# First stage of a spectral convolution: work by two ring slots instead of four, a second set of statistics, and a first product pair inside the transposes

## What was changed

Statistics, refills and first weight loads go by two slots. `cells` becomes two sets, one for each parity of the image, so `early` and its copy fall away; one `bn_stats` now takes two groups of two slots (the two groups interleaved element by element, in the even and odd cells), where it took one group of four slots. The steps of the previous image's statistics stand at other places between the measurements (after two slots 1, 3 and 4 of eight pairs), the second sum over partitions at `q` 4. The first pair of `along_w` of the next image is issued in parts between the transposes of `turn`, which now use banks 2 to 5; `turn` therefore waits for the spectrum copies that read banks 4 and 5.

```diff
--- before.py
+++ after.py
@@ -34,9 +34,7 @@
 DUOS = CHUNK // DUO
 XSLOTS = 8
 BANK = 512
-STATROWS = 64
-MACROS = R // STATROWS
-PER_MACRO = STATROWS // CHUNK
+PAIRED = CHUNKS // 2
 FILLS = C // 4
 GK = KW // 4
 BAND = 4
@@ -47,8 +45,10 @@
 PIECE = C // ROUNDS
 PAIRS = (0, 2, 1, 3)
 TAIL = 4
-TURN_BANKS = (0, 1, 2, 3)
-ROOT_AT, SPECTRUM_AT = 7, (11, 12, 13, 15)
+TURN_BANKS = (2, 3, 4, 5)
+SQUARES_AT, VAR_AT, SCALE_AT = 1, 3, 4
+TOTALS_AT = (1, 4)
+ROOT_AT, SPECTRUM_AT = 5, (11, 12, 13, 15)
 
 
 WAVES = 2 * MODE + 1
@@ -121,9 +121,7 @@
         w_quad = sb("w_quad", [P, 2, C])
         w_cur = sb("w_cur", [P, 2, 2, C])
         scale_quad = sb("scale_quad", [P, 2, N])
-        cells = sb("cells", [P, MACROS, GROUPS, 6])
-        early = sb("early", [P, GROUPS, 6])
-        spread = sb("spread", [P, MACROS, GROUPS, 2])
+        cells = sb("cells", [P, 2, PAIRED, GROUPS, 3])
         sums = sb("sums", [P, GROUPS])
         mean = sb("mean", [P, GROUPS])
         rstd = sb("rstd", [P, GROUPS])
@@ -241,19 +239,18 @@
                              ).then_inc(res_loaded, 16)
             sp.dma_start(bias[0:1, 0:C], res_b.rearrange("(a o) -> a o", a=1)).then_inc(res_loaded, 16)
 
-            def refill(n, macro):
-
-                sp.wait_ge(stats_done, CHUNKS * n + PER_MACRO * (macro + 1))
-                sp.wait_ge(fw_done, CHUNKS * n + PER_MACRO * (macro + 1))
-                for j in range(PER_MACRO):
-                    s = (macro % 2) * PER_MACRO + j
-                    load_duos(s, R // DUO * n + STATROWS // DUO * (macro + 2) + DUOS * j)
+            def refill(n, two):
+
+                sp.wait_ge(stats_done, CHUNKS * n + 2 * (two + 1))
+                sp.wait_ge(fw_done, CHUNKS * n + 2 * (two + 1))
+                for k in (2 * two, 2 * two + 1):
+                    load_duos(k % XSLOTS, DUOS * (CHUNKS * n + k + XSLOTS))
 
             for n in range(N - 1):
-                for macro in range(MACROS):
-                    refill(n, macro)
-            for macro in range(MACROS - 2):
-                refill(N - 1, macro)
+                for two in range(PAIRED):
+                    refill(n, two)
+            for two in range(PAIRED - XSLOTS // 2):
+                refill(N - 1, two)
 
 
             def load_weights(s, it):
@@ -264,11 +261,11 @@
                                  rows[:, ds(4 * it + s % 4, 1), part * GK // 2:(part + 1) * GK // 2, :]
                                  ).then_inc(w_loaded[s], 16)
 
-            for macro in range(2):
-                sp.wait_ge(stats_done, CHUNKS * (N - 1) + PER_MACRO * (MACROS - 1 + macro))
-                sp.wait_ge(fw_done, CHUNKS * (N - 1) + PER_MACRO * (MACROS - 1 + macro))
-                for s in range(4 * macro, 4 * macro + 4):
-                    load_weights(s, 0)
+            for s in range(0, XSLOTS, 2):
+                sp.wait_ge(stats_done, CHUNKS * N - XSLOTS + s + 2)
+                sp.wait_ge(fw_done, CHUNKS * N - XSLOTS + s + 2)
+                load_weights(s, 0)
+                load_weights(s + 1, 0)
             with sp.Fori(0, 7) as it:
                 for s in range(XSLOTS):
                     sp.wait_ge(mix_done, 4 + 8 * it + s + 1)
@@ -481,39 +478,39 @@
                 ins.then_inc(dve_step, 1)
                 dve.wait_ge(dve_step, STEPS * n + steps[0])
 
-            means = cells[:, :, :, 1:5:3]
-            moments = cells[:, :, :, 2:6:3]
-
-            def measure(n, macro, target):
-
-                for j in range(PER_MACRO):
-                    dve.wait_ge(x1_loaded[(macro % 2) * PER_MACRO + j], 32 * (2 * n + macro // 2 + 1))
-                s = (macro % 2) * PER_MACRO
-                rows = ring[:, s:s + PER_MACRO, :].rearrange("p s (h two c) -> p (s h) two c", two=2, c=C)
-                for g in range(GROUPS):
-                    ins = nc.vector.bn_stats(target[:, g, :], rows[:, :, :, 2 * g:2 * g + 2])
-                ins.then_inc(stats_done, PER_MACRO)
+            means = [cells[:, a, :, :, 1] for a in range(2)]
+            moments = [cells[:, a, :, :, 2] for a in range(2)]
+
+            def measure(n, two):
+
+                s = 2 * two % XSLOTS
+                for k in (2 * two, 2 * two + 1):
+                    dve.wait_ge(x1_loaded[k % XSLOTS], 32 * (2 * n + k // XSLOTS + 1))
+                rows = ring[:, s:s + 2, :].rearrange("p s (h c) -> p (s h) c", c=C)
+                for g in range(0, GROUPS, 2):
+                    ins = nc.vector.bn_stats(cells[:, n % 2, two, g:g + 2, :].rearrange("p e k -> p (e k)"),
+                                             rows[:, :, 2 * g:2 * g + 4].rearrange("p h (e c) -> p h c e", e=2))
+                ins.then_inc(stats_done, 2)
 
             def sum_means(n):
                 dve.wait_ge(stats_done, CHUNKS * (n + 1))
 
-                nc.vector.tensor_reduce(sums[:, :], means.rearrange("p m g s -> p g m s"), AX.XY, ALU.add
+                nc.vector.tensor_reduce(sums[:, :], means[n % 2].rearrange("p m g -> p g m"), AX.X, ALU.add
                                         ).then_inc(sums_ready, 1)
 
             def sum_squares(n):
                 steps[0] = 0
                 dve.wait_ge(totals_ready, 2 * n + 1)
                 step(n, nc.vector.tensor_scalar(mean[:, :], psum[:, 2, 0:GROUPS],
-                                                1.0 / (P * MACROS * 2), None, ALU.mult))
-
+                                                1.0 / (P * PAIRED), None, ALU.mult))
+
+                spread = means[n % 2]
                 step(n, nc.vector.tensor_tensor(
-                    spread[:, :, :, :], means,
-                    mean[:, :].rearrange("p (a g b) -> p a g b", a=1, b=1).to_broadcast([P, MACROS, GROUPS, 2]),
-                    ALU.subtract))
-                step(n, nc.vector.tensor_tensor(spread[:, :, :, :], spread[:, :, :, :], spread[:, :, :, :], ALU.mult))
-                step(n, nc.vector.scalar_tensor_tensor(spread[:, :, :, :], spread[:, :, :, :],
-                                                       float(STATROWS * 2), moments, ALU.mult, ALU.add))
-                nc.vector.tensor_reduce(sums[:, :], spread[:, :, :, :].rearrange("p m g s -> p g m s"), AX.XY, ALU.add
+                    spread, spread,
+                    mean[:, :].rearrange("p (a g) -> p a g", a=1).to_broadcast([P, PAIRED, GROUPS]), ALU.subtract))
+                step(n, nc.vector.tensor_tensor(spread, spread, spread, ALU.mult))
+                step(n, nc.vector.scalar_tensor_tensor(spread, spread, float(CHUNK * 8), moments[n % 2], ALU.mult, ALU.add))
+                nc.vector.tensor_reduce(sums[:, :], spread.rearrange("p m g -> p g m"), AX.X, ALU.add
                                         ).then_inc(sums_ready, 1)
 
             def find_var(n):
@@ -541,20 +538,19 @@
                                         ).then_inc(chan_ready, 1)
                 assert steps[0] == STEPS
 
-            for macro in range(MACROS):
-                measure(0, macro, cells[:, macro])
+            for two in range(PAIRED):
+                measure(0, two)
             for n in range(N - 1):
 
                 sum_means(n)
-                measure(n + 1, 0, early)
-                sum_squares(n)
-                dve.wait_ge(stats_done, CHUNKS * (n + 1) + PER_MACRO)
-                nc.vector.tensor_scalar(cells[:, 0, :, :], early[:, :, :], 1.0, None, ALU.mult)
-                measure(n + 1, 1, cells[:, 1])
-                find_var(n)
-                measure(n + 1, 2, cells[:, 2])
-                find_scale_of_image(n)
-                measure(n + 1, 3, cells[:, 3])
+                for two in range(PAIRED):
+                    measure(n + 1, two)
+                    if two == SQUARES_AT:
+                        sum_squares(n)
+                    elif two == VAR_AT:
+                        find_var(n)
+                    elif two == SCALE_AT:
+                        find_scale_of_image(n)
             sum_means(N - 1)
             sum_squares(N - 1)
             find_var(N - 1)
@@ -658,30 +654,39 @@
                 nc.tensor.matmul(psum[:, 2 + which, 0:GROUPS], ones[:, :], sums[:, :], start=True, stop=True
                                  ).then_inc(totals_ready, 1)
 
-            def along_w(n, two, turned_out=False):
-
-                if turned_out:
-                    pe.wait_ge(rows_h_copied, FILLS // 2 * n - 1)
+            def along_w_part(two, j, r):
+
+                rows = slice(C * r, C * (r + 1))
+                for g in range(2):
+                    ins = nc.tensor.matmul(
+                        psum[C * g:C * (g + 1), r, :], fw[rows, j, :],
+                        duo_slot[(2 * two + g) % XSLOTS][rows, :, C * j:C * (j + 1)],
+                        start=j == 0, stop=j == QUAD - 1)
+                if j == QUAD - 1:
+                    ins.then_inc(fw_done, 1)
+
+            def pair_loaded(n, two):
+
+                for k in (2 * two, 2 * two + 1):
+                    pe.wait_ge(x1_loaded[k % XSLOTS], 32 * (2 * n + k // XSLOTS + 1))
+
```

(33 more changed lines are left out.)

## What the kernel has to compute

```python
x_ft = jnp.fft.rfft2(xt, s=(r, r), norm='ortho')          # xt: group-normalised x, NCHW
out0 = jnp.einsum('nixy,xyio->noxy', x_ft[:, :, :m, :m], W0)
out1 = jnp.einsum('nixy,xyio->noxy', x_ft[:, :, r - m:, :m], W1)
...
y = jnp.fft.irfft2(out_ft, s=(r, r), norm='ortho')
return jax.nn.silu(y + res)                                # res = einsum(gn(x), res_w) + res_b
# and around it: x + layer(gn(x))
```

## The kernel as it stood

| what | value |
|---|---|
| median of 3 runs | 1482.58 us (1477.72 to 1482.6) |
| the profiled execution's own time | 1478.32 us |
| its span | 1476.5 us |
| mean granted TensorE clock | 0.961 |
| TensorE (PE) busy | 1283.5 us, 87% |
| VectorE (DVE) busy | 1098.4 us, 74% |
| ScalarE (ACT) busy | 589.9 us, 40% |
| HBM traffic | 330 GB/s over the span |

### Profiler output for the unedited kernel

The page is one execution under the profiler, slowest core; times in us unless marked ns, Lnnn a source line. Parts: engine busy times, 40 slices in busy tenths (PEclk is TensorE's granted clock), DMA queues, the critical chain, the costliest instruction groups (busy, mean ns, idle before and its releaser), DMA issues.

```text
span 1476.5 us, 56792 instructions
## 1 busy us (share of the span) xinstructions
PE 1283.5 (87%) x25666; PEld 846.8 (57%) x25666; DVE 1098.4 (74%) x2155; ACT 589.9 (40%) x844; POOL 115.2 (8%) x124
## 2 busy tenths in 40 slices
PE   5788889779787766764899999999999999999997
PEld 1334434334335766664666666666666666666664
DVE  4789888988885645442288788888878888888886
ACT  1324424423425544442444444444444444444332
POOL 0000000000002322222200101001010010000000
PEclk9999999999998999998999999999999999999999
DMA  9999999999995999996589999999999999999996
GB/s 315 328 308 324 308 322 306 318 291 293 321 290 190 335 363 364 360 368 213 174 315 362 368 378 351 397 363 370 378 346 395 364 369 384 364 354 359 368 370 254
DMA packets 349880, 491.02 MB, mean 333 GB/s; under 512 B 11562, under 2 KB 216394, under 8 KB 349642
## 3 DMA queue, kind: packets, MB, share of 16 engines
q1 hardware_dynamic: 338442, 470.62, 92.5%
q0 software_dynamic: 2496, 8.40, 2.5%
q10 hardware_dynamic: 8704, 8.39, 1.6%
HBM read 344.76 MB, written 142.61 MB: 330 GB/s over the span
## 4 chain that ended last, share of the span: by engine, by line
PE 61%; issue 5%; DMA 1%; ACT 0%; POOL 0%; DVE 0%; DVEq 0%; ACTq 0%; POOLq 0%
PE psum L778 17%; PE psum L790 15%; PE psum L801 10%; PE psum L751 10%; PE psum L765 9%; DMA work<-mixed_modes 0%; POOL work L349 0%; DVE ring L623 0%; DMA mixed_modes<-work 0%; ACT work L434 0%; ACT work L423 0%; ACT work L448 0%; ACT L448 0%; ACT work L433 0%; POOL work L338 0%
## 5 line engine op out<-in xcount | busy, mean ns | idle before, releaser
L623 DVE TENSOR_TENSOR ring<-psum,ring 128x512 f32<-128x512 f32 x512 | 329.3, 685 | 141.6 <-PE psum L801 136.2
L448 ACT ACTIVATE work<-psum 128x1024 f32<-128x1024 f32 x256 | 248.4, 1023 | 390.7 <-PE psum L790 390.6
L617 DVE STREAM_TRANSPOSE work<-ring 128x2048 f32<-128x2048 f32 x128 | 294.5, 2301 | 44.7 <-PE psum L778 44.7
L674 PE MATMUL psum<-ring,const 64*64 64x512 f32 x2048 | 253.0, 635 | 64.9 <-ACT work L378 33.5
L494 DVE BATCH_NORM_STATS2 cells<-ring 128x6 f32<-128x256 f32 x800 | 263.7, 410 | 60.9 <-DMA ring<-x 60.8
L778 PE MATMUL psum<-work,w_cur 32*64 32x512 f32 x4096 | 266.5, 600 | 1.6 <-issue 0.7
L790 PE MATMUL psum<-const,spectrum 64*128 64x256 f32 x2048 | 249.5, 383 | 0.0
L801 PEld LDWEIGHTS psum<-const,work 64*128 64x128 f32 x4096 | 157.9, 139 | 117.4 <-issue 103.0
L790 PEld LDWEIGHTS psum<-const,spectrum 64*128 64x128 f32 x2048 | 185.8, 188 | 20.7 <-issue 1.1
L751 PE MATMUL psum<-ring,work 128*64 128x64 f32 x4096 | 142.3, 234 | 61.4 <-issue 58.2
L674 PEld LDWEIGHTS psum<-ring,const 64*64 64x64 f32 x2048 | 79.8, 141 | 195.5 <-issue 147.2
(11 more groups left out here) (65 smaller groups left out, 567.1 us busy)
## 6 DMA issues: line engine op xcount, KB each, us to landing
ring<-x SPq DMA_DIRECT2D x256, 512.0 KB, 8.4
ring<-x SPq DMA_DIRECT2D x128, 1024.0 KB, 9.8
out<-ring SPq DMA_DIRECT2D x128, 1024.0 KB, 7.0
ring<-w SPq DMA_DIRECT2D x128, 512.0 KB, 8.0
mixed_modes<-work ACTq DMA_DIRECT2D x32, 256.0 KB
work<-mixed_modes POOLq DMA_DIRECT2D x16, 512.0 KB, 10.2
const<-table SPq DMA_DIRECT2D x1, 722.0 KB, 4.2
spare<-table SPq DMA_DIRECT2D x4, 0.0 KB
```

The lines of the kernel that those rows point to most:

```text
L448: nc.scalar.activation(tail_cell[u % 2][:, :, i:i + 3:2, :].rearrange("p m r q -> p r m q"), psum[:, 2 * i:2 * i + 2, :].rearrange("p r (m ...
L617: nc.vector.transpose(xt[u % 2], x_flat[u % USLOTS]).then_inc(xt_ready, 1)
L623: ins = nc.vector.tensor_tensor(row, psum[:, bank, :], row, ALU.add)
L674: ins = nc.tensor.matmul(psum[C * g:C * (g + 1), r, :], fw[rows, j, :], duo_slot[(2 * two + g) % XSLOTS][rows, :, C * j:C * (j + 1)], star ...
```

## On the chip

Change in run time: -3.2%.

| what | before | after |
|---|---|---|
| median | 1481.34 us (1477.72 to 1482.6, 4 runs) | 1433.62 us (1431.39 to 1438.49, 4 runs) |
| ratio | | 0.9682, 95% interval 0.9661 to 0.9704 |
| the profiled execution's own time | 1478.32 us | 1438.49 us |
| its span | 1476.5 us | 1436.7 us |
| end of the last measurement of the first stage | 449.9 us | 406.4 us |

The change makes the kernel 47.7 us faster. In the two profiles the mixing starts 45.2 us earlier.

What follows compares the result with a forecast made beforehand. Three engines near 46 to 48 us an image, the transfers at 48, were taken to give 50 against 56: 42 us less, 3 more from start and end, less 5 for handshakes, 40 in all; 1442 us, range 1427 to 1462.

Steps and rivals of the forecast that it cites:

- What bounds the stage: First stage: transfers set the pace below full rate, 349 GB/s with the queue full, only 175 in the neighbouring window.
- What makes the gaps: First stage: refills wait until four slots are measured and multiplied; refills by two leave six in flight instead of four.
- The forecast's size of the gaps: First stage: about 60 us are transfer gaps and a last block waiting for four slots; 384 us at full rate.
- The time of an image: First stage: 50 us an image against 56 before, over seven images 42 us less; VectorE needs 47, transfers 48.
- TensorE with the pair hidden among the transposes: First stage: eight pairs take 38.6 us, ScalarE's copies 7.43; with one pair hidden TensorE needs about 46 an image.
- Start and end of the stage: First stage: starting and ending on two slots gains some 3 us; new handshakes cost some 5 us.
- The tail stays: After the first stage: 27 us to the mixing and 999 us after it stay, so the gain arrives whole.
- The way to the other side: VectorE's interleaved bn_stats: 330 to 450 ns each would mean 62 us an image, kernel about 1530; slower overall: 0.03.

## Afterwards

### Why the prediction came out as it did

Forecast were 1442 us (1427 to 1462) and measured 1433.62 us. The main cause of the 47.7 us (1481.34 to 1433.62 us) is that measuring and refilling no longer both go by four slots of a ring of eight. With both by two, but the first product pair and the statistics steps at their old places, the kernel took 1431.13 us; with measuring and refilling also put back to four, 1478.82 us, 1.0002 of the kernel before (0.9970 to 1.0034). Put back singly they cost little: refills by four alone 1442.01 us (8.4 us more than the 1433.62), waiting for four slots before measuring alone 1440.75 us (9.6 us more than the 1431.13).

A loop explains it (the sums of this paragraph are estimates from rows of the traces; what the runs show are the times above). Half the ring had to be filled, then wholly used, before a refill of it was issued. Four slots (4.19 MB) take 12.0 us at 349 GB/s (the rate of a window without a hole), and in the kernel before, around the hole that begins at 408 us, the bytes began about 1.5 us after the release at 410.46, when TensorE had ended, and had landed by 426.36, 15.9 us after it. Measuring them takes 10.54 us. So one turn of the loop is 26.4 us at least, two of them make an image (52.8 us), and each delay by the statistics steps or a late TensorE comes on top: 54.8 us were measured. The transfers alone need 48.1 us (16.78 MB at 349 GB/s). Measuring from two slots hides half of the 10.54 us under the landing, refilling by two starts the transfers half a block earlier; either takes about 5 us out of each turn, and a turn of 21 us is under the 24 us that the transfers of all eight slots need, so that either alone all but fills them.

Point by point:

- **What bounds the stage.** Forecast: the transfers, held below their full rate by gaps. Right: 310 GB/s in the middle of the stage became 346, and the holes are gone.
- **What makes the gaps.** Forecast: a refill that waits until four slots are measured and multiplied, with the remedy of six slots in flight. Half right. The remedy works by itself: with refills by two, and VectorE still waiting for four slots, the kernel took 1440.75 us, most of the gain. But with the refill by four put back and all else as changed, only 8.4 us of 47.7 were lost, where a cause that lay in the refill alone would have taken back most. This step failed: the gaps need the coarse measuring as well, which the forecast named only for the last block. The forecast's size of the gaps, about 60 us with the last block, is also 6 us short of its own terms (450 less 384 is 66); no later term used it.
- **The time of an image.** Forecast: 50 us against 56. Measured: 49.4 against 54.8, so 37.5 us over seven images and not 42. The 56 was 1.2 us too long: no row was given for it, and 449.9 us over eight images, which is 56.2, would hold the slower first image too. The 50 was 0.6 us too long: the image came within 1.3 us of the 48.1 us of its transfers.
- **TensorE with the pair hidden among the transposes.** Forecast: it brings TensorE to about 46 us an image, beside 47 and 48 for the others. It wasn't needed. With the pair behind the transposes the kernel took 1431.51 us against 1433.62 with it inside. TensorE was then busy 298 of 325 us, and the image took 48.9 us. The 46 is also the sum of eight pairs and the copies (38.6 + 7.4), in which no pair is hidden yet, so the forecast put no figure on what the hiding saves.
- **Start and end of the stage.** Forecast: 3 us gained, 5 us lost to handshakes. Measured: 6.0 us gained on the first image and 1.6 us on the stretch before the mixing. A loss to handshakes has no row of its own; the image is 0.5 us longer with the pair inside than with it behind the transposes (49.4 against 48.9), and the medians differ by 2.1 us, which is within their spread. So the forecast of 40 is 42 + 3 - 5, and the two profiles show 37.5 + 6.0 + 1.6, 45.2 us: one term was too large, and the other two too small by more. That the total came this close is in part luck, as the misses offset each other. The last 2.5 us of the 47.7 lie between medians and profiles and have no row.
- **The tail stays.** Forecast: 27 us to the mixing and 999 us behind it. Before they were 27.6 and 999.0 us. Measured after: 25.9 us, and 1004.4 us in the profiled execution, the slowest of its four; 999.3 us in the profile of the variant with the pair behind the transposes. Right, within the spread of the runs.
- **The way to the other side**, a slower `bn_stats` in the interleaved order: it didn't happen. Sixteen took 5.32 us, 333 ns each, and 32 in a row 10.55 us, against 10.54 for 32 before.

The Trainium skill, "Trainium Kernel Development and Optimization", section Best Practices, advises to double-buffer so that transfers and computing overlap. The trace agrees with the aim and shows that two halves weren't enough here: the kernel before had them and was 39 GB/s short of the full rate in the middle of the stage (310 against 349), as each half was filled whole, used whole and only then refilled. The ring was the same size after, and the middle of the stage moved 346 GB/s.

Still open: through which engine the loop ran most. Before, the DMA queue waited 72.9 us for TensorE and 68.3 us for VectorE (20 to 385 us), and TensorE itself was late in part because ScalarE waited 44.5 us for the scales that VectorE made late: in the last image ScalarE waited 8.38 us for them, until 439.55, and TensorE's next pair 5.74 us, until 442.81. With the steps of the statistics at their old places in the changed kernel that wait was 10.8 us and nothing was lost; with measuring and refilling by four it was 46.3 us. No run separates the wait, or the lower clock of TensorE that came with the holes, from the loop that brings them. Nor is it shown what now sets the 49.4 us, apart from the transfers' 48.1: VectorE was busy 309 of 325 us, TensorE 311, and the transfers ran at 346 of 349 GB/s.

### What to carry to other kernels

Count the loop of a ring's block in time: from the release that lets it be refilled, over the filling and landing, to the end of its whole use. It should stay under the time in which the whole ring streams at the full rate. Here it was 26.4 us at least against 24.0 us for eight slots, and the transfers had holes (the rule is worked out from this kernel alone). When producer and consumer both go by half the ring, either one made finer can open the loop: here either alone kept all but 8 to 10 us of the gain. So put both back together before the credit goes to one. Where an edit comes with several others, put each back alone and then all: here the moved pair and the moved statistics steps had no measurable part in 47.7 us.

### What the runs showed of the hardware

- With 1 KB packets in requests of 512 KB, the transfers of `x` in the changed kernel ran at 345 to 352 GB/s in most slices of 7 us and never above, with a DMA share of 1.09 to 1.10: a share of 0.97 (before, middle of the stage) wasn't full. The third stage, with requests of 1 MB, moved 396 GB/s in one slice. The Trainium skill, "DMA: Bandwidth & Descriptors", section Where 436 GB/s comes from, says that the HBM side binds such transfers at about 358 GB/s, a stack's 716 GB/s divided by its two cores. This kernel ran on one core, and its 396 GB/s are above that share: the figure did not bind it here.
- `bn_stats` over 128 x 256 float32 costs the same with the elements of two groups interleaved at a stride of 8 bytes as with contiguous pairs (32 in a row took 10.55 and 10.54 us). Two of the small steps did get slower on every third element: the square, in place, took 519 ns against 425 ns on a dense tile of the same size, and the reduction of the squares 599 against 420 ns.
- The granted TensorE clock rose when the holes went: 0.96 in the middle of the stage before, 1.00 after, and 0.96 again with measuring and refilling put back to four. Before, TensorE was busy 4.71 of the 10 us from 320 us on, and in the next 10 us the clock was granted at 0.66, part of it at the lower of the two levels (1.2 GHz of 2.4). A pair's 32 products that began at 442.8 us, with 0.50 granted from 440 to 445 us and 0.89 from 445 to 450 us, took 5.27 us, and 3.66 us where 1.00 was granted.
